# A fused decoder stage with fewer, longer rounds, loads in pieces, and a fold moved into the stage before it

**Profiler page.** How to read it: one execution, slowest core, us unless ns; L and a number is a source line. 1 busy time by engine, 2 the same in 40 slices (tenths; PEclk the granted TensorE clock), 3 DMA queues, 4 the chain that set the end, 5 groups by cost and what they waited for, 6 DMA issues and landing times.

```text
span 745.2 us, 20564 instructions
## 1 busy us (share of the span) xinstructions
PE 645.0 (87%) x6687; PEld 509.0 (68%) x6687; DVE 446.9 (60%) x1687; ACT 339.9 (46%) x814; POOL 284.9 (38%) x512
## 2 busy tenths in 40 slices
PE   2996899999639999997999999999968799999980
PEld 1665777777428999986777878878855566666660
DVE  2994799999533444434354465555554666666655
ACT  2552656656316666652435435443323244444440
POOL 2431555655332222214242212150543655555551
PEclk9998999999959999999999999999989799999995
DMA  7580000010089999907930000000011223333325
GB/s 205 141 268 13 20 22 19 18 23 16 5 139 145 158 168 150 156 7 195 370 115 3 2 1 2 2 30 1 29 43 47 65 82 87 83 81 82 84 73 176
DMA packets 84455, 61.97 MB, mean 83 GB/s; under 512 B 21008, under 2 KB 73616, under 8 KB 84224
## 3 DMA queue, kind: packets, MB, share of 16 engines
q1 hardware_dynamic: 80016, 54.15, 35.7%
q0 software_dynamic: 2528, 5.20, 2.0%
q10 hardware_dynamic: 1808, 1.31, 0.6%
HBM read 37.42 MB, written 23.22 MB: 81 GB/s over the span
## 4 chain that ended last, share of the span: by engine, by line
PE 56%; DVE 19%; issue 13%; POOL 6%; ACT 3%; DMA 2%; SPq 1%; DVEq 1%; POOLq 0%; ACTq 0%
PE banks L902 6%; PE banks L1273 6%; PE banks L1757 5%; PE banks L1758 5%; PE banks L1775 5%; PE banks L894 3%; PE banks L1767 3%; DVE top L704 2%; DVE pr L706 2%; DVE tot L716 2%; DVE h L319 2%; PE banks L1263 2%; PE banks L885 2%; PE banks L887 2%; POOL routed_rows L1688 2%
## 5 line engine op out<-in xcount | busy, mean ns | idle before, releaser
L312 POOL TENSOR_TENSOR rstd<-ve,neghalf 128x1 f32<-128x1 f32 x80 | 45.0, 562 | 180.8 <-DVE ve L306 180.7
L1903 POOL DMA_INDIRECT answers<-yn,answer_at x47 | 49.2, 1047 | 64.5 <-DVE yn L1867 62.9
L1406 DVE SCALAR_TENSOR_TENSOR X<-banks,gate,X 128x128 f32<-128x128 f32 x128 | 36.0, 345 | 59.1 <-PE banks L1273 59.1
L1775 PEld LDWEIGHTS banks<-narrow_mem,ghid 128*128 128x128 f32 x376 | 49.8, 195 | 29.9 <-issue 29.9
L1273 PE MATMUL banks<-wpo,ghid 128*128 128x128 f32 x512 | 63.9, 278 | 2.6 <-DVE X L1406 2.6
L1055 DVE TENSOR_TENSOR YT<-YT,banks 128x64 f32 x104 | 23.0, 221 | 70.0 <-PE banks L910 62.6
L1841 DVE TENSOR_TENSOR ghid<-ghid,banks 128x512 f32<-128x512 f32 x47 | 32.3, 687 | 53.6 <-PE banks L1758 53.6
L1273 PEld LDWEIGHTS banks<-wpo,ghid 128*128 128x128 f32 x512 | 60.5, 192 | 5.7 <-issue 2.5
L1623 ACT ACTIVATE ghid<-banks 128x512 f32<-128x512 f32 x64 | 38.3, 598 | 54.5 <-PE banks L1265 51.2
L1089 POOL CAST zx<-HT 128x128 fp32r x104 | 28.7, 300 | 86.4 <-PE banks L887 77.4
L1775 PE MATMUL banks<-narrow_mem,ghid 128*128 x376 | 51.0, 280 | 7.4 <-DVE yn L1859 6.6
(11 more groups left out here) (278 smaller groups left out, 1653.4 us busy)
## 6 DMA issues: line engine op xcount, KB each, us to landing
routed_rows<-pad_row SPq DMA_DIRECT2D x1, 16576.5 KB, 111.1
w<-in_L_ffn_W SPq DMA_DIRECT2D x2, 4096.0 KB, 26.8
gb<-in_gamma_beta SPq DMA_DIRECT2D x47, 128.0 KB, 3.1
xg<-routed_rows SPq DMA_DIRECT2D x47, 64.5 KB
narrow_mem<-in_L_ffn_Wa SPq DMA_DIRECT2D x1, 2048.0 KB, 12.3
wpi<-in_proj_inT SPq DMA_DIRECT2D x1, 1024.0 KB, 18.3
ctxT<-in_ctxT SPq DMA_DIRECT2D x32, 32.0 KB, 2.3
ctxd<-in_ctx SPq DMA_DIRECT2D x32, 32.0 KB, 2.2
```

Of the source, the lines that this page charges most:

```text
L312: POOL.tensor_tensor(z.rstd[n % 2][:], z.ve[n % 2][:], neghalf[:, 0:1], ALU.pow).then_inc(z.root, 1)
L1406: DVE.scalar_tensor_tensor(out=X[:, t, :], in0=narrows[:, j * P:(j + 1) * P], scalar=gate[:, t, e:e + 1], in1=X[:, t, :], op0=ALU.mult, op ...
L1775: m = PE.matmul(bank[5][:, 0:D], prodT[n % 2][:, c, :], narrow_mem[:, bass.ds(e + c * D, D)], start=(c == 0), stop=(c == C1 - 1))
L1903: POOL.indirect_dma_start(a["answers"], bass.IndirectOffsetOnAxis(ap=answer_at[n % ANSWERS][:, 0:1], axis=0), yn[n % ANSWERS][:], None).th ...
```

**Timings so far.**

- median of three runs: 746.27 us (745.09 to 750.17)
- the profiled execution: 746.52 us, its span 745.2 us
- TensorE matmul busy: 645.0 us, 87%, 6687 instructions
- TensorE weight load busy: 509.0 us, 68%
- VectorE busy: 446.9 us, 60%
- ScalarE busy: 339.9 us, 46%
- GpSimd busy: 284.9 us, 38%
- chain that ended last: PE 56%, DVE 19%, issue 13%, POOL 6%, ACT 3%, DMA 2%
- mean granted TensorE clock: 0.961

**Computes.**

```python
x = x + _L0_attn_ref(_layernorm(x), ...)     # linear attention: elu(q)+1, elu(k)+1, 16 heads of 8
x = x + _L0_xattn_ref(_layernorm(x), ctx_512, ...)   # softmax cross-attention, 16 heads of 64
x = x + _L0_ffn_ref(_layernorm(x), ...)      # 8 zones, the top 3 of each sequence, gelu, 128 -> 512 -> 128
x = x + _L1_attn_ref(_layernorm(x), ...)     # causal linear attention, 8 heads of 16, below
x = x + _L1_xattn_ref(_layernorm(x), ctx_512, itok, ...)  # 8 ensembles, 128 -> 256 -> 128, chosen per token, weighed
x = x + _L1_ffn_ref(_layernorm(x), ...)      # 16 experts, top 2 of each token, silu(x W1) * (x W3) W2, a norm of each
```

```python
scores = jnp.einsum('bhcd,bhed->bhce', qq, kk) * mask
intra = jnp.einsum('bhce,bhed->bhcd', scores, vv)
z = jnp.cumsum(k, axis=1)
denom = jnp.maximum(jnp.abs(jnp.sum(q * z, axis=-1)), DENOM_EPS)[..., None]
o = rmsnorm(o / denom, norm_w)
return o.reshape(b, s, H * D) @ Wo.T      # written here in short
```

**Patch.**

- The load of x is split into three pieces (tiles 0 and 1, 2 to 5, 6 to 15), the constants into two, and the output weight, with the second part of the constants, is waited for later; VectorE waits for each piece of x on its own.
- The fold stage is gone: its products and copies are steps in the last iterations of linear attention.
- A causal tile passes through three rounds k, k+1 and k+2 with several dependent steps in each round. Six rounds run ahead of the first expert (13 ticks before), and then a round spans two turns, with an expert in each; there are 33 turns as before.
- No idle products anywhere (seven per tick of the first 13, and five ahead of the sums at the end of the zones).
- The rounding of the ensemble weights, in 16 parts, is spread over the six rounds.

```diff
+        x_cuts = (0, 2, 6, T)
+        consts_cut = CONST_WIDTHS[0] + CONST_WIDTHS[1]
+
+        def x_load(i):
+            tiles = slice(x_cuts[i], x_cuts[i + 1])
+            x_ld[i].on(SP.dma_start(X[:, tiles, :], a["x"].rearrange("b s d -> (b s) d").rearrange("(t p) d -> p t d", p=P)[:, tiles, :]))
+
         def sync_first():
-            first_ld.on(SP.dma_start(X[:], a["x"].rearrange("b s d -> (b s) d").rearrange("(t p) d -> p t d", p=P)))
-            first_ld.on(SP.dma_start(consts[:], a["consts"]))
+            x_load(0)
             first_ld.on(SP.dma_start(wq0[:], a["L0_attn_wq"]))
             first_ld.on(SP.dma_start(wkv0[:, 0:D], a["L0_attn_wk"]))
             first_ld.on(SP.dma_start(wkv0[:, D:2 * D], a["L0_attn_wv"]))
+            x_load(1)
+            x_load(2)
+            second_ld.on(SP.dma_start(consts[:, consts_cut:], a["consts"][:, consts_cut:]))
 
...
         def scalar_first():
-            first_ld.on(ACTE.dma_start(wo0[:], a["L0_attn_wo"]))
+            first_ld.on(ACTE.dma_start(consts[:, 0:consts_cut], a["consts"][:, 0:consts_cut]))
             first_ld.on(ACTE.dma_start(bq0[:], a["L0_attn_bq"].rearrange("(n o) -> n o", o=1)))
             first_ld.on(ACTE.dma_start(bkv0[:, 0:D], row(a["L0_attn_bk"])))
             first_ld.on(ACTE.dma_start(bkv0[:, D:2 * D], row(a["L0_attn_bv"])))
             first_ld.on(ACTE.dma_start(bo0[:], row(a["L0_attn_bo"])))
+            second_ld.on(ACTE.dma_start(wo0[:], a["L0_attn_wo"]))
...
             PE.wait_ge(o_moved0, n + 1)
             if n > 0:
                 PE.wait_ge(streamed0, n)
+            else:
+                PE.wait_ge(second_ld.sem, second_ld.n)
             PE.matmul(bank[6][:, 0:P], oT[n % 2][:], wo0[:], start=True, stop=True).then_inc(projected0, 1)
...
                 run(lin_out, m - 7)
                 run(lin_turn, m - 6)
+                if m == T + 2:
+                    fold_queries()
+                if m in (T + 4, T + 5):
+                    fold_values(m - T - 4)
...
+        def lin_moments(n):
+            if n in x_cuts:
+                DVE.wait_ge(x_ld[x_cuts.index(n)].sem, 16)
+            norm_moments(n0, n)
+
         def vector_linear():
             DVE.wait_ge(filled.sem, filled.n)
-            DVE.wait_ge(first_ld.sem, first_ld.n)
             for m in range(T + 7):
                 run(lin_norm_apply, m - 1)
-                run(lambda n: norm_moments(n0, n), m)
+                run(lin_moments, m)
                 run(lin_mask, m - 4)
                 run(lambda n: norm_gather(n0, n), m)
...
                 run(lin_bias, m - 2)
                 run(lin_stream, m - 7)
+                if m == T + 1:
+                    cross_moments(0)
+                if m == T + 3:
+                    fold_query_move()
+                if m in (T + 5, T + 6):
+                    fold_value_move(m - T - 5)
...
+                if m == T + 3:
+                    fold_query_copy()
+                if m in (T + 5, T + 6):
+                    fold_value_copy(m - T - 5)
...
         def lin_add(n):
             POOL.wait_ge(n0.normed, n0.base + n + 1)
+            if n == 2:
+                POOL.wait_ge(second_ld.sem, second_ld.n)
             POOL.tensor_tensor(X[:, n, :], X[:, n, :], bo0[:], ALU.add).then_inc(n0_added, 1)
...
+            norm_root(nx, 0)
             POOL.drain().then_inc(pool_end, 1)
 
 
 
-        def tensor_fold():
-            ends(PE, 1)
+        value_banks = ((2, 0), (1, 3))
+
+        def quarter(j):
+            return slice(j % 4 * P, (j % 4 + 1) * P)
+
+        def fold_queries():
+
             PE.wait_ge(cx_ld.sem, cx_ld.n)
+            PE.wait_ge(n0.moved, n0.base + T)
+            PE.wait_ge(parts_made, 4 * T)
             for k in range(2):
                 for j in range(4 * k, 4 * k + 4):
-                    m = PE.matmul(bank[k][:, j % 4 * P:(j % 4 + 1) * P], wqT[:, j, :], wkT[:, j, :], start=True, stop=True)
+                    m = PE.matmul(bank[k][:, quarter(j)], wqT[:, j, :], wkT[:, j, :], start=True, stop=True)
                 m.then_inc(folded, 1)
-            for k in range(2):
-                for j in range(4 * k, 4 * k + 4):
-                    for g in range(2):
-                        half = slice(g * DX, (g + 1) * DX)
-                        m = PE.matmul(bank[2 + 2 * g + k][:, j % 4 * P:(j % 4 + 1) * P], wvT[half, j, :], wox[half, j, :], start=True, stop=True)
-                m.then_inc(folded, 1)
-            PE.drain().then_inc(pe_end, 1)
-
-        def vector_fold():
-            ends(DVE, 1)
-            cross_moments(0)
-            for k in range(2):
-                DVE.wait_ge(folded, k + 1)
-                DVE.tensor_copy(wqk[:, 4 * k:4 * k + 4, :], bank[k][:].rearrange("p (j n) -> p j n", j=4)).then_inc(fold_moved_v, 1)
-            DVE.wait_ge(folded, 4)
-            DVE.tensor_copy(wvo[:, 1, 4:8, :], bank[5][:].rearrange("p (j n) -> p j n", j=4)).then_inc(fold_moved_v, 1)
-            DVE.drain().then_inc(dve_end, 1)
-
-        def scalar_fold():
-            ends(ACTE, 1)
-            for g, k in ((0, 0), (1, 0), (0, 1)):
-                ACTE.wait_ge(folded, 3 + k)
-                ACTE.activation(wvo[:, g, 4 * k:4 * k + 4, :], bank[2 + 2 * g + k][:].rearrange("p (j n) -> p j n", j=4),
-                                ACT.Copy).then_inc(fold_moved_a, 1)
-            ACTE.drain().then_inc(act_end, 1)
-
-        def pool_fold():
-            ends(POOL, 1)
-            norm_root(nx, 0)
-            POOL.drain().then_inc(pool_end, 1)
+
+        def fold_values(k):
+            PE.wait_ge(biased, T)
+            if k == 0:
+                PE.wait_ge(fold_moved_v, 1)
+            else:
+                PE.wait_ge(fold_moved_a, 1)
+                PE.wait_ge(sums_masked, 2 * T)
+            for j in range(4 * k, 4 * k + 4):
+                for g in range(2):
+                    half = slice(g * DX, (g + 1) * DX)
+                    m = PE.matmul(bank[value_banks[k][g]][:, quarter(j)], wvT[half, j, :], wox[half, j, :], start=True, stop=True)
+            m.then_inc(folded, 1)
+
+        def quarters(k):
+            return bank[k][:].rearrange("p (j n) -> p j n", j=4)
+
+        def fold_query_move():
+            DVE.wait_ge(folded, 1)
+            DVE.tensor_copy(wqk[:, 0:4, :], quarters(0)).then_inc(fold_moved_v, 1)
+
+        def fold_query_copy():
+            ACTE.wait_ge(folded, 2)
+            ACTE.activation(wqk[:, 4:8, :], quarters(1), ACT.Copy).then_inc(fold_moved_a, 1)
+
+        def fold_value_move(k):
+            DVE.wait_ge(folded, 3 + k)
+            DVE.tensor_copy(wvo[:, 0, 4 * k:4 * k + 4, :], quarters(value_banks[k][0])).then_inc(fold_moved_v, 1)
+
+        def fold_value_copy(k):
+            ACTE.wait_ge(folded, 3 + k)
+            ACTE.activation(wvo[:, 1, 4 * k:4 * k + 4, :], quarters(value_banks[k][1]), ACT.Copy).then_inc(fold_moved_a, 1)
 
...
                 run(lambda n: zone_narrow(n, zone[n]), n - 2, ZSLOTS)
                 run(zone_y_turn, n - 3, ZSLOTS)
-            keep_busy(5, bank[0])
...
-        starts = [n if n < G else 2 * n - G + 1 for n in range(T)]
-        round_parts = [range(0, 3), range(3, 6)] + G * [()] + [range(6 + 2 * k, 8 + 2 * k) for k in range(5)]
-
-        def tile_at(tick, lag, step):
-
-            if tick - lag in starts:
-                step(starts.index(tick - lag))
-
-        def outs_before_sum(n):
-
-            tick = starts[n] + 5
-            return sum(start + 7 < tick + (tick < ENS_FROM) for start in starts)
-
-        def sums_before_out(n):
-            tick = starts[n] + 7
-            return sum(start + 5 < tick + (tick >= ENS_FROM) for start in starts)
-
-        def parts_at(tick, step):
-
-            if tick < len(round_parts):
-                for n in round_parts[tick]:
-                    step(n)
-
-        def expert_at(tick, step):
-            n = tick - ENS_FROM
+        def expert_at(n, step):
             if 0 <= n < GROUPS * EX:
                 step(n // EX, n % EX, n)
 
-        def through(tick):
-
-            return sum(start + ENS_LAG < tick for start in starts)
+        def through(n):
+
+            return max(0, min(T, (n + 8) // 2))
 
...
-        def keep_busy(count, there=narrows):
-
-            for _ in range(count):
-                PE.matmul(there[:, 0:P], ident, ident, start=True, stop=True)
-
         def tensor_layer():
-            ends(PE, 4)
+            ends(PE, 3)
             PE.wait_ge(a_ld.sem, a_ld.n)
             PE.wait_ge(filled.sem, filled.n)
             PE.wait_ge(wo1_scaled, 1)
@@ -1321,42 +1339,45 @@
             PE.wait_ge(ens_ld.sem, ens_ld.n)
             PE.wait_ge(t_ld.sem, t_ld.n)
             PE.wait_ge(r_step.sem, r_at["made"])
-            for k in range(TICKS):
-                g, e = divmod(k - ENS_FROM, EX)
+            for k in range(ENS_FROM):
+                run(causal_score, k - 1)
+                run(causal_spread_root, k - 2)
+                run(causal_mix, k - 1)
+                run(causal_turn, k)
```

(201 more changed lines are left out.)

34 lines of the change are left out of this document (16 added, 18 removed).

**Predicted.** VectorE was taken to set the pace in linear attention, with the ramp of the fused layer as largest term. 4.5 + 4 + 18 - 3 - 3 - 3 = 17.5 us less, about 729 us, range 718 to 740.

**After the run.** The edit saved 1.2% of the run time.

The changed kernel takes 737.51 us in the median of four executions (737.06 to 739.4), and the kernel before took 746.09 us beside it. The ratio is 0.988, with a 95% interval of 0.984 to 0.992, so the change is faster by 1.2%. The profiled execution took 737.06 us, its span is 735.8 us; the span before was 745.2.

What follows compares the result with a forecast made beforehand.

Steps and rivals of the forecast that it cites:

- The start: Start of linear attention: with less loaded ahead, VectorE is ready to project near 6.5 us, not 11.06; minus 4.5 us.
- The fold: Between linear and cross-attention: 6.8 us without tile progress move into linear attention's tail, adding about three VectorE copies; minus 4.
- The ramp: Fused layer before the first expert: 13 ticks near 54 us become six rounds of about 36; minus 18.
- 3 us for the clock: Ramp without idle products: part of it should run at clock 0.50, with longer matmuls in each chain; plus 3.
- The turns: Turns with experts: two terms, a causal tile moved behind the first expert and new waits, plus 3 each.
- work that moves behind the first expert: Turns: about one causal tile moves there, where TensorE has only 0.35 us free in 11; plus 3.
- new waits: Turns: a late mask or a late norm by VectorE; plus 3 over all.
- The rival of a time of 753 us: Clock 0.50 all ramp, 9 us rounds: ramp gives nothing, turns lose 15; about 753 us, no chance of its own.

**Why the prediction was right in its direction and too large in its size.**

The time fell from 746.09 to 737.51 us, and the forecast was 729 with a range of 718 to 740. The main causes of the gain are two. The ramp of the fused layer (its part before the first expert) takes 41.3 us in place of 51.6: six rounds, the later ones of 6.5 to 7.0 us, in place of 13 ticks of about 4. And the split loads let the first norm root run at 7.96 us in place of 11.94. Two things took much of it back: a lower clock of TensorE, which the forecast had only in the ramp, and the turns with experts, which take 124.8 us up to turn 23 in place of 119.2. The traces' 9.4 us are, but for rounding, 4.0 at the start, 3.0 up to cross-attention, minus 3.4 in it, minus 0.3 from there to the fused layer, 10.3 in the ramp, minus 5.6 up to turn 23, 0.2 up to turn 31, and 1.3 in the last stage, which no step of the forecast had and no run explains. That the time fell inside the range was partly luck: it lies 2.5 us from the upper end, and the place of the low clock alone moves cross-attention by 4.4 us from one execution to another. A gain of over 1%, for which the forecast gave 0.88, is likely but not certain: the interval of the ratio ends at 0.992.

- **The start, forecast at minus 4.5.** It gave minus 4.0. VectorE sets the pace of linear attention, so most of the lead stayed: at the last norm root of linear attention it was 3.7 us (43.87 us in place of 47.52).
- **The fold, moved into the end of linear attention and forecast at minus 4. This step failed, by 4.4 us in the traces.** Up to the first norm of cross-attention 3.0 us were saved, and then TensorE ran at 0.50 for most of the next 13 us: its first 16 products took 3.78 us in place of 2.05, and the stage 130.0 us in place of 126.6. With the clock held by idle products the stage took 126.8 us, which shows that the low clock lengthened it. With the fold put back as a stage the kernel took 738.34 us, the same as with it moved. In the kernel before, the fold's own products ran at the low clock (16 in 3.62 us), and the stage behind began at the full one; the forecast took the stage behind as unchanged. That the move itself brings the low clock is not shown: with the fold moved and no idle products near it the stage also took 125.8 and 126.8 us, and with the fold as a stage of its own it once took 128.1, with a low clock at its start.
- **The ramp, forecast at 36 us in place of 54, with 3 us for the clock. The largest miss, 4.7 us.** Half of it, 2.4 us, lies in the ramp of the kernel before: the tick of 4.3 us was read between the first mask and the first expert and taken for all 13 (which would be 55.9 us, put at 54), but the first ticks are shorter, and the ramp took 51.6 us from its first root. The other 2.3 us lie in the new one, 41.3 us in place of 36 and 3. A round was forecast at 6 to 6.5 us and took 6.5 to 7.0. With idle products that kept the clock at 1.00 a round took 6.65 us and the ramp 38.5, so the clock's 3 us were sized well (2.8 us measured, up to 4.5 by my estimate), and the rest is hand-overs. One of them is longer than it is alone: GpSimd spreads the queries in 1.04 us, and VectorE's norm beside it takes 1.05 us where it takes 0.35 alone.
- **The turns, forecast at plus 3 for work that moves behind the first expert and plus 3 for new waits.** The sum was right (plus 5.6) and its parts were not. Turns 0 to 16 became 3.3 us shorter, with 1.9 us of idle time of TensorE in place of 4.5. Turns 17 to 22 became 8.9 us longer. Of that 3.5 us are one wait that the forecast didn't name: GpSimd's list has the root of the group norms and two indirect transfers ahead of the root of a tile's norm. With the transfers one turn later and nothing else changed that wait was gone, turn 17 took 6.6 us in place of 10.3, and the kernel took 732.71 us. The other 5.4 go with 80 matmuls more in these turns. In the kernel before, where a tile had nine ticks, a root also stood behind four such transfers, and nothing waited for it. Its timeline:

```profile
492.41 0.15 DVE L306 TENSOR_SCALAR ve<-mv 128x1 f32<-128x1 f32 x1
492.44 0.96 POOL L1688 DMA_INDIRECT routed_rows<-rows,row_at  x1 [0.30 <-issue]
493.42 0.59 POOL L312 TENSOR_TENSOR rstd<-ve,neghalf 128x1 f32<-128x1 f32 x1
495.12 1.13 DVE L1406 SCALAR_TENSOR_TENSOR X<-banks,gate,X 128x128 f32<-128x128 f32 x4 [2.56 <-PE banks L1273]
496.17 0.35 DVE L319 TENSOR_SCALAR h<-X,mv,rstd 128x128 f32<-128x128 f32 x1
```

The variance is ready at 492.56 and the root done at 494.01, while VectorE comes to the norm only at 496.17.

- **The rival of a time of 753 us,** a clock of 0.50 through the whole ramp with rounds of 9 us, did not come: the clock averaged 0.68 over the ramp, and in an execution with 0.59 the ramp took 41.8 us. As the hand-overs set the steady rounds, the clock could not cost that much.

The low clock at the start of cross-attention is not the same in each execution. The stage, with the same code, took 125.8 us at a clock of 1.00 in the profiled execution of the kernel with 18 idle products in each round of the ramp, 126.8 at 0.99 in that with 8 or 9, 128.0 at 0.96 in that with the loads and the fold alone, 130.0 at 0.95 in that of the changed kernel, and 130.2 at 0.93 in that with the transfers one turn later. Those edits lie behind the stage. Four of the eight traces also have a low clock at the output products of one of the last two tiles of cross-attention (64 matmuls in 3.56 to 3.64 us in place of 1.98), and the other four, the kernel before and the changed one among them, don't. In the Trainium skill, "TensorE: Matmul & The Clock Gate", section "What's actually happening", the monitor that sets the clock watches activity in windows that run freely and don't restart with the kernel, so that the place of a transition varies from run to run. The traces agree in that the same code meets the low clock at different places. All four executions of the changed kernel took 737.06 to 739.4 us; which execution gets which clock there, and why these four fell so alike, stays open. So does the exact share of the move of the fold: it saves 3.1 to 3.3 us up to the first norm of cross-attention in every trace, and what is left of that at the stage's end depends on where the clock is low; the run with the loads and the fold alone didn't settle it.

**What to carry to other kernels.**

When a pipeline is made shorter by putting more dependent steps into a round, take each engine's list and look for anything long and rare in it (here two indirect transfers of a microsecond on GpSimd): a step that had slack in a deep pipeline can have none in a short one, and starting these transfers one turn later gave 3.5 us. When idle time of TensorE is taken out or moved, ask where its clock will be low next, since the stage behind can pay for it, and look at more than one execution. Idle products are worth it only inside a wait: with 8 or 9 in each round, about the length of the waits, the ramp took 38.5 us in place of 41.3, and with 18 it took 51.4 and the kernel 7 us more.

**What the runs showed of the hardware.**

VectorE's norm of 128x128 takes 0.34 to 0.35 us, but 1.05 us when it starts just after GpSimd's multiplication of 128x512 (1.04 us): it started at 357.20 and ended at 358.25, and GpSimd's ended at 358.17. In the Trainium skill, "SBUF — State Buffer", section "Who interferes with whom", an instruction of VectorE in a mode that takes both ports and one of GpSimd exclude each other for a whole instruction, and a tensor_scalar can be in such a mode. The trace agrees in the main: GpSimd began 0.07 us ahead, and VectorE ended 0.08 us behind it. As that is less than the 0.34 us that the norm takes alone, part of the norm must have passed before GpSimd's end.

A product of 128x128 in fp32 with the identity shows as two matmuls and takes 0.24 us at the full clock (12 in 2.92 us). An indirect transfer keeps GpSimd for 0.96 to 1.22 us, with 0.30 us between two, so four of them in a row close its list for 5 us (488.38 to 493.40 us in the kernel before).
